# A graph layer on one core: edges picked by masks of known rank, lists summed by accumulating transposes

### Which function is being tuned?

```python
def _L0_gnn_ref(x, edge_index, W, b):        # 100,000 nodes of 96, 150,000 edges sorted by dst
    messages = x[src] @ W + b
    out = jax.ops.segment_sum(messages, dst, num_segments=num_nodes)
    deg = jnp.clip(segment_sum(ones, dst), 1.0, None)
    return out / deg[:, None]

h = jnp.maximum(_layernorm(x, axis=-1), 0.0)
return x + _L0_gnn_ref(h, edge_index, W, b)
```

### Which lines change?

- The pick: `order` holds each edge's number in its segment minus its target plus the segment's first target, made by GpSimd from an iota and two `tensor_tensor` over 125x1200. The keys for round k are one `scalar_tensor_tensor` over all segments of a batch, `(order > 8k - 0.5) * key`, written to one of two buffers ahead of the round; `match_replace` is gone.
- The lists: TensorE sums the three pieces by transposes that accumulate in PSUM, with separate banks for the two blocks; VectorE clips on the way out and releases the gathers after the source half. The tests of the list ends are made from single columns.
- Step 0's own statistics, normalising, targets and hits stand ahead of the lists' tests; each engine but SyncE and GpSimd reads the flag after the first three steps.

```diff
+            link(pool.iota(order[:, :], [[0, SEGS], [1, SEG]], base=0, channel_multiplier=0))
...
+            link(pool.tensor_tensor(order[:, :], order[:, :], e_dst[:, :], ALU.subtract))
+            seats = order.rearrange("p (s e) -> p s e", s=SEGS)
+            pool.wait_ge(p_chain, C)
+            pool.tensor_tensor(seats, seats, e_dst.rearrange("p (s e) -> p s e", s=SEGS)[:, :, 0:1]
+                               .to_broadcast([SEG_ROWS, SEGS, SEG]), ALU.add).then_inc(seat_ready, 1)
...
-            pool.wait_ge(table_ready, 1)
             for s in range(STEPS):
                 r = s % RING
-                if s == 1:
-                    pool.wait_ge(table_ready, BLOCKS)
+                if s % BLOCK_STEPS == 0:
+                    pool.wait_ge(src_ready, s // BLOCK_STEPS + 1)
...
+            dve.wait_ge(seat_ready, 1)
             def pick(j0, j1):
+                part = slice(j0 * SEG, j1 * SEG)
+                made, taken = {}, {}
+                def mask(k):
+                    if k > 2:
+                        dve.wait_ge(d_chain, taken[k - 2])
+                    link(dve.scalar_tensor_tensor(out=masked[k % 2][:, part], in0=order[:, part],
+                                                  scalar=8.0 * k - 0.5, in1=key_row[:, part], op0=ALU.is_gt,
+                                                  op1=ALU.mult))
+                    made[k] = C
                 for k in range(ROUNDS):
-                    taken = {}
+                    if k < ROUNDS - 1:
+                        mask(k + 1)
+                    if k > 0:
+                        dve.wait_ge(d_chain, made[k])
                     for j in range(j0, j1):
-                        if k > 0:
-                            dve.wait_ge(d_chain, replaced[j])
-                        link(dve.max(found[:, j, 8 * k:8 * k + 8], key[:, j, :]))
-                        taken[j] = C
-                    if k < ROUNDS - 1:
-                        for j in range(j0, j1):
-                            dve.wait_ge(d_chain, taken[j])
-                            link(dve.match_replace(out=key[:, j, :], in_to_replace=found[:, j, 8 * k:8 * k + 8],
-                                                   in_values=key[:, j, :], imm_value=0.0))
-                            replaced[j] = C
+                        keys = key_row if k == 0 else masked[k % 2]
+                        link(dve.max(found[:, j, 8 * k:8 * k + 8], keys[:, j * SEG:(j + 1) * SEG]))
+                    taken[k] = C
...
-            own_statistics(0, 0)
+            own_statistics(0, 0).then_inc(own_stats_ready, 1)
+            dve.wait_ge(own_std_ready, 1)
+            dve.reciprocal(ln[:, 0, 1, 0:GT], ln[:, 0, 0, 0:GT]).then_inc(own_inverse_ready, 1)
...
+            for g in range(BLOCKS):
...
+                dve.wait_ge(turned, 2 * g + 1)
+                link(dve.tensor_scalar(src_table[:, steps, 0:SHARED].rearrange("p s (w t) -> p t s w", t=FULL),
+                                       turned_full(0), 0.0, float(N - 1), ALU.max, ALU.min))
+                for w in range(PAIRS_STEP):
+                    link(dve.tensor_scalar(src_table[w * HALF:(w + 1) * HALF, steps, SHARED], turned_half(0, w),
+                                           0.0, float(N - 1), ALU.max, ALU.min))
+                settle()
+                dve.sem_inc(src_ready, 1)
+                dve.wait_ge(turned, 2 * g + 2)
+                link(dve.tensor_tensor(tgt_table[:, steps, 0:SHARED].rearrange("p s (w t) -> p t s w", t=FULL),
...
+            targets(0, 0)
+            for w in range(GROUP):
+                hits(0, 0, w)
...
-                link(dve.tensor_tensor(wpairs[:, g, 0], wpairs[:, g, 0], wpairs[:, g, 1], ALU.add))
-                settle()
-                link(dve.tensor_tensor(wpairs[:, g, 0], wpairs[:, g, 0], wpairs[:, g, 2], ALU.add))
...
-            broken = edges_broken(act)
-            deviation(0, 0)
+            act.wait_ge(own_ln_ready, 1)
+            for k in range(GT):
+                act.activation(h[:, 0, k, 0:D], x_in[:, 0, k // TILES, k % TILES * D:k % TILES * D + D], ACT.Relu,
+                               bias=ln[:, 0, 2, k:k + 1], scale=ln[:, 0, 1, k:k + 1])
...
             for g in range(BLOCKS):
-                pe.wait_ge(wedge_ready, g + 1)
-                if g > 0:
-                    pe.wait_ge(table_ready, g)
+                pe.wait_ge(wpairs_loaded[g], 16 * SPREAD)
                 for kind in range(2):
...
+                    for t, (slots, first) in enumerate(((P, 0), (P, P), (P, 2 * P), (HALF, FULL * P), (P, PACKED - P))):
+                        for i in range(SPREAD):
+                            got = wpairs[:, g, i, :].rearrange("p (c k) -> p k c", k=2)[:, kind, first:first + slots]
+                            last = pe.matmul(ps[0:slots, bank, t * TABLE_ROWS:(t + 1) * TABLE_ROWS], got,
+                                             ident[0:TABLE_ROWS, 0:TABLE_ROWS], start=(t == 0 and i == 0),
+                                             stop=(t == FULL + 1 and i == SPREAD - 1), is_transpose=True)
+                    last.then_inc(turned, 1)
...
-            iterations(pe, body)
+            broken = iterations(pe, body, lambda: edges_broken(pe))
```

More of the change, by code:

```diff
@@ L89, in gnn_layer @@
     FAULTS = 3 + BLOCKS * TESTS
-    TURNS = 2 * (FULL + PAIRS_STEP)
     EDGE_TILES = E // EDGE_ROWS
@@ L172, in gnn_layer @@
         rev_pos = early_sb("rev_pos", [SEG_ROWS, SEG])
+        order = early_sb("order", [SEG_ROWS, SEGS * SEG], I32)
+        masked = [hit1.rearrange("p r a n -> p (r a n)")[0:SEG_ROWS, i * SEGS * SEG:(i + 1) * SEGS * SEG]
+                  for i in range(2)]
         found = early_sb("found", [SEG_ROWS, SEGS, CAP])
@@ L201, in gnn_layer @@
         wpairs = early_sb("wpairs", [TABLE_ROWS, BLOCKS, SPREAD, (PACKED + 1) * 2])
-        wedge = early_sb("wedge", [TABLE_ROWS, BLOCKS, 2, PACKED + 1])
+        brink = early_sb("brink", [TABLE_ROWS, BLOCKS, TESTS])
+        base_row = early_sb("base_row", [P, PAIRS])
         wtest = early_sb("wtest", [TABLE_ROWS, BLOCKS, TESTS])
@@ L222, in gnn_layer @@
         ahead_ready = sem("ahead_ready")
+        seat_ready = sem("seat_ready")
         far_found = sem("far_found")
@@ L230, in gnn_layer @@
         wpairs_loaded = [sem(f"wpairs_loaded{i}") for i in range(BLOCKS)]
-        wedge_ready = sem("wedge_ready")
         turned = sem("turned")
-        table_ready = sem("table_ready")
+        src_ready = sem("src_ready")
+        own_stats_ready = sem("own_stats_ready")
+        own_std_ready = sem("own_std_ready")
+        own_inverse_ready = sem("own_inverse_ready")
+        own_ln_ready = sem("own_ln_ready")
         faults_ready = sem("faults_ready")
@@ L441, in _ @@
                           channel_multiplier=0, allow_small_or_imprecise_dtypes=True).then_inc(c_pool, 1)
+            link(pool.iota(base_row[:, :], [[PAIR, PAIRS]], base=0, channel_multiplier=0,
+                           allow_small_or_imprecise_dtypes=True))
+            pool.wait_ge(p_chain, C)
+            pool.tensor_scalar(base_row[:, PAIRS - PAIRS_STEP:], base_row[:, PAIRS - PAIRS_STEP:], float(-BACK), None,
+                               ALU.add).then_inc(c_pool, 1)
             link(pool.memset(later[:, :], 1.0))
@@ L607, in _ @@
             dve.tensor_reduce(faults[0:SEG_ROWS, 1:3], gap[:, :, :], AX.X, ALU.add).then_inc(tests_ready, 1)
+            dve.wait_ge(seat_ready, 1)
             def pick(j0, j1):
-                replaced = {}
+                part = slice(j0 * SEG, j1 * SEG)
[7 more added lines that the diff above has]
+                    made[k] = C
                 for k in range(ROUNDS):
-                    taken = {}
+                    if k < ROUNDS - 1:
+                        mask(k + 1)
+                    if k > 0:
+                        dve.wait_ge(d_chain, made[k])
                     for j in range(j0, j1):
-                        if k > 0:
-                            dve.wait_ge(d_chain, replaced[j])
-                        link(dve.max(found[:, j, 8 * k:8 * k + 8], key[:, j, :]))
-                        taken[j] = C
-                    if k < ROUNDS - 1:
-                        for j in range(j0, j1):
-                            dve.wait_ge(d_chain, taken[j])
-                            link(dve.match_replace(out=key[:, j, :], in_to_replace=found[:, j, 8 * k:8 * k + 8],
-                                                   in_values=key[:, j, :], imm_value=0.0))
-                            replaced[j] = C
+                        keys = key_row if k == 0 else masked[k % 2]
+                        link(dve.max(found[:, j, 8 * k:8 * k + 8], keys[:, j * SEG:(j + 1) * SEG]))
+                    taken[k] = C
             def split(j0, j1):
@@ L679, in _ @@
             dve.tensor_copy(start_i[:, :], start[:, :]).then_inc(start_ready, 1)
-            own_statistics(0, 0)
-            for g in range(BLOCKS):
-                dve.wait_ge(wpairs_loaded[g], 16 * SPREAD)
```

(141 more changed lines are left out.)

### What does the profiler show before the change?

The page is one execution under the profiler, slowest core; times in us unless marked ns, Lnnn a source line. Parts: engine busy times, 40 slices in busy tenths (PEclk is TensorE's granted clock), DMA queues, the critical chain, the costliest instruction groups (busy, mean ns, idle before and its releaser), DMA issues.

```text
span 685.3 us, 15446 instructions
## 1 busy us (share of the span) xinstructions
PE 596.7 (87%) x3744; PEld 488.8 (71%) x3744; DVE 645.1 (94%) x2644; ACT 563.0 (82%) x1534; POOL 486.4 (71%) x518
## 2 busy tenths in 40 slices
PE   3000178999999999999999999999999999999997
PEld 2000167888788888888888888888888888888886
DVE  6993769999999999999999999999999999999994
ACT  2100077999999999999999999999999999999995
POOL 6185577777777777777777777777777777777740
PEclk9999999999999999999999999999999999999999
DMA  7013125666566666666666666666656666666652
GB/s 219 31 26 98 26 73 141 171 165 163 172 175 176 167 166 167 174 175 178 174 167 165 168 173 178 175 177 171 164 160 178 175 178 175 167 170 167 169 149 88
DMA packets 89068, 105.41 MB, mean 154 GB/s; under 512 B 13046, under 2 KB 80630, under 8 KB 89050
## 3 DMA queue, kind: packets, MB, share of 16 engines
q1 hardware_dynamic: 72630, 79.11, 37.0%
q0 software_dynamic: 16000, 24.90, 18.3%
q10 hardware_dynamic: 420, 1.21, 0.5%
HBM read 64.35 MB, written 40.81 MB: 153 GB/s over the span
## 4 chain that ended last, share of the span: by engine, by line
PE 72%; POOL 12%; DVE 7%; issue 4%; DMA 3%; SPq 0%; ACT 0%; POOLq 0%; DVEq 0%; ACTq 0%
PE ps L1086 21%; PE ps L1062 14%; POOL x_far L509 12%; PE ps L1075 10%; PE ps L1068 10%; PE ps L1073 7%; PE ps L1069 6%; PE ps L1076 4%; DVE key L622 2%; DVE found L617 2%; DMA e_src<-in_src_dram 1%; DMA wpairs<-packed,start_i 1%; DMA x_far<-in_x_dram,src_table 1%; DMA packed<-pairs,rank_i 0%; POOL wpairs L496 0%
## 5 line engine op out<-in xcount | busy, mean ns | idle before, releaser
L509 POOL DMA_INDIRECT x_far<-in_x_dram,src_table x462 | 448.5, 971 | 147.3 <-issue 140.5
L992 ACT ACTIVATE h<-x_in,ln 128x96 f32<-128x96 f32 x792 | 309.1, 455 | 0.0
L1086 PE MATMUL ps<-Waug,zT 97*128 97x97 f32 x1584 | 213.7, 271 | 0.0
L1086 PEld LDWEIGHTS ps<-Waug,zT 97*128 97x128 f32 x1584 | 210.2, 192 | 2.6
L986 ACT ACTIVATE h<-x_far,ln 128x96 f32<-128x96 f32 x462 | 192.0, 457 | 17.7 <-DVE ln L799 17.7
L774 DVE TENSOR_SCALAR hit<-node,far_n 128x360 f32<-128x360 f32 (+3 forms) x462 | 190.9, 437 | 0.0
L829 DVE SCALAR_TENSOR_TENSOR y<-ps,recip,x_in 128x96 f32<-128x96 f32 x792 | 188.8, 303 | 0.2
L1062 PE MATMUL ps<-ident,h 128*97 128x128 f32 x792 | 143.4, 290 | 13.1 <-ACT h L992 13.1
L1062 PEld LDWEIGHTS ps<-ident,h 128*97 128x97 f32 x792 | 95.1, 164 | 23.1 <-ACT h L992 13.6
L966 ACT ACTIVATE zT<-ps 97x384 f32<-97x384 f32 x198 | 94.3, 476 | 21.0 <-PE ps L1069 17.9
L568 DVE BATCH_NORM_STATS2 stats<-x_in 128x6 f32<-128x192 f32 x396 | 110.1, 343 | 0.0
(11 more groups left out here) (124 smaller groups left out, 325.4 us busy)
## 6 DMA issues: line engine op xcount, KB each, us to landing
x_in<-in_x_dram SPq DMA_DIRECT2D x132, 288.0 KB, 3.3
out_dram<-y SPq DMA_DIRECT2D x132, 288.0 KB
x_far<-in_x_dram,src_table POOLq DMA_INDIRECT x462
packed<-zeros ACTq DMA_DIRECT2D x3, 394.7 KB
e_dst<-in_dst_dram SPq DMA_DIRECT2D x1, 525.0 KB, 4.9
e_src<-in_src_dram SPq DMA_DIRECT2D x1, 525.0 KB, 5.7
packed<-pairs,rank_i POOLq DMA_INDIRECT x12, 3.2
wpairs<-packed,start_i POOLq DMA_INDIRECT x6, 4.4
```

Source lines behind the costliest of these rows:

```text
L509: pool.indirect_dma_start(out=x_far[:, r, t, :], out_offset=None, in_=x, in_offset=bass.IndirectOffsetOnAxis(ap=src_table[:, s, t:t + 1], ...
L992: done = act.activation(h[:, r, k, 0:D], x_in[:, r, w, t * D:t * D + D], ACT.Relu, bias=L[:, 2, k:k + 1], scale=L[:, 1, k:k + 1])
L1086: last = pe.matmul(ps[:, 4 + w, t * A:(t + 1) * A], zT[:, w, t * P:(t + 1) * P], Waug[:, :], start=True, stop=True)
```

### What were the times without the change?

| What | Value |
|---|---|
| median of three (lowest to highest) | 686.87 us (686.41 to 690.16) |
| the profiled execution, its time and its span | 687.01 us, 685.3 us |
| busy: VectorE, TensorE, ScalarE, GpSimd | 94%, 87%, 82%, 71% |
| chain that ended last: PE, POOL, DVE | 72%, 12%, 7% |
| first far gather starts | 72.75 us |
| TensorE's first product of step 0 starts | 89.41 us |

### What was expected?

GpSimd's far gathers were taken to bound the kernel up to 181 us and TensorE after that. The lists' -3.3 us and the pick's -1 us summed to -4.3 us, giving 682.7 us, range 680.2 to 685.8.

### What happened to the run time?

Run time stayed within half a per cent, down by 0.49%.

The changed kernel takes 683.97 us (median of 22 runs, 681.83 to 689.08) against 687.53 us before (22 runs, 685.46 to 690.16): a ratio of 0.9951, with a 95% interval of 0.9937 to 0.9966. That is 3.4 us (2.3 to 4.3 by the interval), where 4.3 were forecast. The profiled execution took 682.82 us, its span is 681.1 us.

The account below looks back on a forecast made before the run.

Parts of the forecast that it names:

- within 0.5%: Whole kernel's time: the case that it changes by no more than 0.5% either way, chance 0.34.
- faster by over 0.5%: Whole kernel's time: the case that it falls by more than 0.5%, chance 0.60.
- What counts is the start of the first far gather: Far gathers: the time follows when the first one starts, 72.75 us in the kernel before.
- The lists: 3.3 us: From the lists' landing to the first gather, 6.7 us before: the new summing starts the gather about 3.3 us earlier.
- The pick: masks save 4.1 us in the first batch: Before the scatters: six rounds save 4.1 us, key preparation starts 3 us later or more, net about -1 us.
- GpSimd and VectorE exclude each other there: Key preparation before the pick: GpSimd's two added tensor_tensor block VectorE, delaying its start by 3 us or more.
- The early step 0 is worth nothing: First step after the tables: its own work becomes early, but the gathers bind there, so no term in the sum.
- The gathers make the chain up to 181 us: Once far rows are gathered: GpSimd's gathers, 1.25 us apart, set the pace up to 181 us, TensorE after that.
- The strongest way to the other side: Pick: GpSimd's two operations and the masks block each other more, it ends 4 us later, time 688 us; slower, 0.06.

### Why was the prediction right, and where it was not?

The outcome, 3.4 us less and inside the forecast range, comes from the new way of the lists: TensorE sums the three pieces while it turns them, and the gathers are released after the source half. With the old lists put back and everything else of the change left in, the time was 688.42 us, a ratio of 1.0011 (0.9999 to 1.0023) to the kernel before; with the new lists alone it was 684.66 us, a ratio of 0.9967 (0.9955 to 0.9978). The full change has 0.9951 (0.9937 to 0.9966). No run has the summing without the early release. By the trace of the changed kernel the target half is done at 71.43 us, so without the release the first gather would have started at about 71.8 us (an estimate) and not at 70.05: about half of the 3.5 us that the lists save before it.

How near the number came is in part luck. The first gather moved 2.7 us and not 4.3, since the pick cost 0.8 us where it was to give 1; the time then fell by 0.7 us more than the gather moved, which lies within the interval. And 0.49% less falls just inside "within 0.5%", which had the smaller chance (0.34) beside "faster by over 0.5%" (0.60); the interval holds both.

- *What counts is the start of the first far gather.* Right for the first steps, blurred at the end. With five of six variants (the change itself, or with one part of it put back or made otherwise) the 16th half step (VectorE finishes each step of 1,536 nodes in two halves), 167 us into the kernel before, had moved as the first gather had, to about 0.5 us: 2.0 to 3.7 us earlier for gathers 2.3 to 3.6 us earlier, and 2.0 us later for one 1.5 us later; with the lists alone it was 5.3 us earlier for 3.3. In the rest of the traced executions gathers that landed late stopped VectorE for up to 1.7 us at a time: 8.9 us in all with the lists alone, none with the full change. So a lead of 5.3 us at the 16th half step was 0.3 us at the last one with the lists alone, and 2.6 became 4.2 us with the full change.
- *The lists: 3.3 us, by fifteen transposes of 1.9 us, 0.6 of latency and 0.7 of clips.* Right, and nearly to the term. These terms add up to 3.2 us, which leaves a saving of 3.5 of the 6.7 us and not the 3.3 written. From landing to first gather it is now 3.1 us, a saving of 3.5: the transposes took 2.0 us, the clips 0.8, the signals 0.3. In all five traced kernels with the new lists this way lasted 3.1 us, in both with the old ones 6.7.
- *The pick: masks save 4.1 us in the first batch, the key preparation starts 3 us later, net 1 us gained.* This is the step that failed, in its size and so in its sign. A round went from 2.37 to 1.81 us, so six rounds save 3.4 us and not 4.1: a mask takes 0.78 us and not 0.7, and 0.05 more goes between the operations. The pick started 3.2 us later (19.28 against 16.08 us), as forecast. What was left out is that the first mask too has two inputs in SBUF and meets GpSimd's `tgt` operation (a `tensor_tensor` of 672 elements), which has moved behind the new ones: 1.70 us in place of 0.78. So 3.2 + 0.9 - 3.4 = +0.7 us by these terms, and 0.5 us by the trace, where the first batch is picked at 31.91 us and not 31.42. GpSimd's own operations meet the next masks, and the first scatter starts 0.68 us later. With the old pick put back the first gather came 0.8 us earlier (69.27 us against 70.05); the time, 684.29 us or 0.9961 (0.9940 to 0.9983), can't tell the two picks apart.
- *GpSimd and VectorE exclude each other there.* Right, and it is what ate the pick's gain: a VectorE operation of 15 elements took 2.72 us beside GpSimd's first new operation, where it had taken 0.17, and one of 1200 took 3.41 us behind the second, where it had taken 1.40. With one GpSimd operation of that size in place of two, the rest made by ScalarE, the pick started 1.45 us earlier, the first gather 0.9 us, and the kernel took 682.82 us, 0.9941 (0.9925 to 0.9957), a time that can't be told from the full change's.
- *The early step 0 is worth nothing, since the gathers bind there.* Borne out by the first steps, not resolved by the time. TensorE starts 4.6 us earlier (84.80 against 89.41 us), but by VectorE's fifth half step the kernel is 3.4 us ahead, and at the sixteenth, 167 us into the kernel before, 2.6 us, the shift of the first gather (2.7). With step 0 put back behind the tables the time was 685.0 us, 0.9963 (0.9946 to 0.9979), against 0.9951: the difference is 0.8 us, give or take 1.5. That it keeps gathers from landing late is a rival that the single traces suggest and don't settle.
- *The gathers make the chain up to 181 us.* That was so before and isn't after: the chain leaves them at 95 us. The sum didn't hang on it, because where none lands late the gathers and VectorE both run at about 8.88 us a step, so the shift stays whichever leads.

The strongest way to the other side, the pick ending 4 us later, was the right worry with too large a size: the first batch ended 0.5 us later.

### What carries over to other kernels?

Before a helper operation is given to an idle engine, look at whose reads it meets: two GpSimd operations that were off the critical path moved the start of the pick by 3.2 us, and the 3.4 us that six cheaper rounds saved were used up. When a short serial stretch lies between a landing and the first use, count its operations and hand-overs: twenty-four operations on two engines became fifteen transposes and three clips, and 6.7 us became 3.1. Compare variants at several fixed steps of the loop as well as at the end: over 22 runs each the end varied by 4.7 us in the kernel before and by 7.3 in the changed one, and a lead at one step (4.5 us at the 33rd half step with the lists alone) can be gone at the last (0.3 us).

### What did the runs show of the hardware?

A VectorE `tensor_tensor` of 15 elements a partition took 2.72 us beside a GpSimd `tensor_tensor` of 1200, and, where GpSimd had one such operation in place of two, a `tensor_scalar` of 12 elements with one input 2.57 us. In the kernel before three `max` took 0.58 us beside a GpSimd `tensor_tensor` of 336 elements and 0.58 beside a scatter's issue, and where ScalarE made the keys' order its twelve activations ran beside VectorE's work at 0.28 us each. GpSimd seems to wait in turn: its second operation lasted 3.35 us beside a VectorE operation of 1.40, where one of 1199 elements took 2.18 in the kernel before. The Trainium skill, page "SBUF — State Buffer", section "Who interferes with whom", counts `tensor_scalar` among the operations that can take the ports shared with GpSimd, and leaves one-input operations outside those modes free; the 2.57 us and the `max` agree with it.

Fifteen transposes that add three pieces in PSUM ran at 0.13 us each, as the ten that only turned (1.34 us from the first start to the last end). So adding in PSUM cost nothing beyond the transposes, but three pieces need three times as many: fifteen in place of five for the source half. They took 2.0 us at a granted clock of 1.00 and at 0.50.
